# Sandwich kernel of two transformer layers: order of the rotated keys' and queries' transfers, of GpSimd's power, and of the second sequence's norm

**Trace summary.** The page is one execution under the profiler, slowest core; times in us unless marked ns, Lnnn a source line. Parts: engine busy times, 40 slices in busy tenths (PEclk is TensorE's granted clock), DMA queues, the critical chain, the costliest instruction groups (busy, mean ns, idle before and its releaser), DMA issues.

```text
span 2107.4 us, 31897 instructions
## 1 busy us (share of the span) xinstructions
PE 1917.6 (91%) x12224; PEld 1199.5 (57%) x12224; DVE 1281.6 (61%) x3097; ACT 1132.0 (54%) x2141; POOL 269.0 (13%) x401
## 2 busy tenths in 40 slices
PE   3978999989999899988999999998999989998687
PEld 1656666446664566636765466645666456663334
DVE  3862676457673685746765576745857368563633
ACT  1833654647536474375645566464753657436162
POOL 4021010030101301021010301003010120101001
PEclk7989999999999999999999999999999999999698
DMA  5707000043000610007000250004300070000000
GB/s 161 238 27 199 1 6 1 1 115 106 11 1 1 173 48 11 1 15 205 1 11 1 80 141 6 6 1 128 93 11 1 1 199 22 6 1 1 1 6 6
DMA packets 44769, 107.68 MB, mean 51 GB/s; under 512 B 6077, under 2 KB 7114, under 8 KB 44106
## 3 DMA queue, kind: packets, MB, share of 16 engines
q1 hardware_dynamic: 43946, 103.55, 17.2%
q0 software_dynamic: 672, 2.10, 0.3%
HBM read 61.59 MB, written 44.04 MB: 50 GB/s over the span
## 4 chain that ended last, share of the span: by engine, by line
PE 61%; DVE 13%; ACT 7%; issue 4%; DMA 4%; POOL 3%; SPq 1%; DVEq 0%; POOLq 0%; ACTq 0%
PE ps L694 15%; PE ps L686 13%; PE ps L513 5%; PE ps L522 5%; DMA rotated<-lo 4%; ACT pt L916 4%; PE ps L657 3%; PE ps L498 3%; PE ps L617 3%; PE ps L532 2%; DVE nm L1163 2%; PE ps L499 2%; DVE pb L1119 2%; PE ps L641 1%; DVE nm L1110 1%
## 5 line engine op out<-in xcount | busy, mean ns | idle before, releaser
L926 ACT ACTIVATE hid<-ps,f0b 128x512 f32<-128x512 f32 x288 | 196.1, 688 | 308.4 <-PE ps L686 288.9
L1163 DVE TENSOR_REDUCE nm<-ps 128x4 f32<-128x2048 f32 x128 | 293.1, 2290 | 74.9 <-PE ps L617 74.9
L876 ACT ACTIVATE pb<-ps,nm 128x128 f32<-128x128 f32 (+3 forms) x512 | 268.6, 532 | 121.1 <-DVE nm L1110 120.4
L694 PEld LDWEIGHTS ps<-f0w,hid 128*128 128x128 f32 x2304 | 270.4, 192 | 36.8 <-issue 33.5
L694 PE MATMUL ps<-f0w,hid 128*128 128x128 f32 x2304 | 285.8, 279 | 0.0
L1110 DVE TENSOR_REDUCE nm<-ps 128x1 f32<-128x128 f32 (+3 forms) x512 | 233.2, 485 | 65.7 <-PE ps L499 59.3
L916 ACT ACTIVATE pt<-ps 128x1024 f32<-128x1024 f32 x256 | 239.7, 1023 | 43.4 <-PE ps L645 43.4
L686 PE MATMUL ps<-xta,f0w 128*128 128x512 f32 x504 | 239.3, 606 | 2.2 <-ACT xta L853 2.2
L347 POOL TENSOR_SCALAR rstd<-mv 128x2 f32<-128x2 f32 x128 | 28.0, 219 | 1639.6 <-DVE mv L1052 1638.0
L498 PE MATMUL ps<-ks,qs 128*128 128x128 f32 (+3 forms) x512 | 204.4, 401 | 0.0
L1269 DVE SCALAR_TENSOR_TENSOR acc<-ps,comb,acc 128x128 f32<-128x128 f32 x416 | 116.9, 344 | 136.3 <-PE ps L694 136.1
(11 more groups left out here) (153 smaller groups left out, 2608.5 us busy)
## 6 DMA issues: line engine op xcount, KB each, us to landing
qs<-rotated SPq DMA_DIRECT2D x128, 256.0 KB, 4.9
rotated<-hi SPq DMA_DIRECT2D x40, 512.0 KB, 6.2
rotated<-lo SPq DMA_DIRECT2D x40, 512.0 KB, 7.0
ks<-rotated SPq DMA_DIRECT2D x64, 256.0 KB, 6.3
f0w<-f0w SPq DMA_DIRECT2D x2, 2304.0 KB
x<-x SPq DMA_DIRECT2D x8, 256.0 KB, 2.6
f1w<-f1w SPq DMA_DIRECT2D x2, 1024.0 KB
out<-x POOLq DMA_DIRECT2D x8, 256.0 KB, 2.4
```

What stands on the lines that cost most here:

```text
L694: last = pe.matmul(ps[:, y_bank(k, b, e), m * P:m * P + P], hid[e % 2][:, f, m * P:m * P + P], g["w2"][:, e, f, :], start=(f == 0), stop=( ...
L876: act.activation(pb[:, h % 2, SEG[i]:SEG[i] + n], ps[:, u % 4, 0:n], ACT.Exp, bias=nm[:, u % 8:u % 8 + 1], accum_out=sums[:, h % 2, i:i + ...
L926: act.activation(hid[e % 2][:, m, :], ps[:, 4 + u % RING, :], ACT.Gelu_apprx_tanh if k == "b" else ACT.Gelu, bias=g["b1"][:, e, m:m + 1]). ...
L1163: dve.tensor_reduce(nm1[:, i, :, hq], ps[:, 0:GROUPS, :], AX_X, ALU.max, negate=True).then_inc(c_nm, 1)
```

**Starting point.**

| what | value |
|---|---|
| median of three runs | 2111.7 us (2109.43 to 2111.8) |
| profiled execution: its own time | 2109.44 us |
| profiled execution: span | 2107.4 us |
| mean granted TensorE clock | 0.964 of full speed |
| TensorE busy | 1917.6 us (91%) |
| VectorE busy | 1281.6 us (61%) |
| ScalarE busy | 1132.0 us (54%) |
| GpSimd busy | 269.0 us (13%) |
| bytes moved | 107.68 MB, mean 51 GB/s |

**Computes.**

```python
# stage a: grouped attention, 16 query heads over 4 key heads, 64 wide, causal, with rotary embedding
q = (x @ Wq).reshape(B, T, 16, 64).transpose(0, 2, 1, 3)
k = (x @ Wk).reshape(B, T, 4, 64).transpose(0, 2, 1, 3)
v = (x @ Wv).reshape(B, T, 4, 64).transpose(0, 2, 1, 3)
q, k = _apply_rope(q, cos, sin), _apply_rope(k, cos, sin)
att = softmax(where(mask, q @ k.T / sqrt(64), -inf))
return (att @ v).transpose(0, 2, 1, 3).reshape(B, T, 1024) @ Wo
# stage b: 8 experts of 512 units, the best two by softmax of the router's logits, and a shared one, gelu
sel_w, sel_idx = top_k(softmax(xf @ router_w.T + router_b), 2)
return shared_out + sum_e comb[:, e] * _ffn(xf, w1[e], b1[e], w2[e], b2[e])
# stage c: attention with 16 heads, 8 wide, no mask, no output projection
# stage d: router of two layers, 4 experts of 512 units, the best two by softmax over all four
```

**Change tried.** The second sequence's input is read at the start into x2, which is free until then, and its norm runs inside the first attention (VectorE at heads 13 and 14, TensorE's transposes ahead of its last two projection steps). The keys come back in two portions: head 0 ahead of the first query group, heads 1 to 3 behind the writes of the second query pair (p = 2); TensorE's head 0 waits for the first portion and head 4 for the rest. On GpSimd the router's power stands ahead of the sums of pair 3 instead of pair 4, and the first norm's root ahead of the selection matrices. TensorE waits for the first residual ahead of the second sequence's projections. The functions of GpSimd move up unchanged but for phase_a.

```diff
@@ -242,6 +242,10 @@
         FFN = {"b": dict(n=E0 + 1, routed=E0, w1=f0w1, b1=f0b1, w2=f0w2, b2=f0b2, rb=r0b),
                "d": dict(n=E1, routed=E1, w1=f1w1, b1=f1b1, w2=f1w2, b2=f1b2, rb=r1b2)}
 
+        def src_of(k, b):
+
+            return x2 if (k, b) == ("a", 1) else SRC[k]
+
         def xt_bank(k, b):
 
             if k == "a" or k == "c" and isinstance(b, int) and b == NSEQ - 1:
@@ -282,28 +286,36 @@
             sp.dma_start(ident[:], io["ident"]).then_inc(s_ident, 16)
             for name, dst in FIRST:
                 sp.dma_start(dst if name in ("cos", "sin") else dst[:], io[name]).then_inc(s_w, 16)
+            sp.dma_start(x2[:], x_dram[1]).then_inc(a_in1, 16)
 
             def a_rope(b):
 
                 if not (isinstance(b, int) and b == 0):
                     sp.wait_ge(res_done["a"], b)
                     sp.dma_start(x0[:], x_dram[b]).then_inc(a_in, 16)
+                def keys(heads, landed):
+                    for r in range(4):
+                        src = rotated[0, r // 2, :, r % 2, :].rearrange("(h j) t -> j h t", j=HALF)[:, heads, :]
+                        rows = slice(HALF * r, HALF * r + HALF)
+                        swapped = slice(HALF * ((r + 2) % 4), HALF * ((r + 2) % 4) + HALF)
+                        sp.dma_start(ks1[rows, heads, :].bitcast(F32), src).then_inc(landed, 16)
+                        sp.dma_start(ks2[swapped, heads, :].bitcast(F32), src).then_inc(landed, 16)
+
                 for p in range(1 + NG):
                     sp.wait_ge(a_hi, 5 * b + p + 1)
                     sp.dma_start(rotated[p, 0], hi[:, p % 2].bitcast(F32)).then_inc(a_scr, 16)
                     sp.wait_ge(a_lo, 5 * b + p + 1)
                     sp.dma_start(rotated[p, 1], lo[:, p % 2].bitcast(F32)).then_inc(a_scr, 16)
+                    if p == 2:
+                        keys(slice(1, KV0), a_kst)
                     sp.wait_ge(a_scr, 160 * b + 32 * p + 32)
-
+                    if p == 0:
+                        keys(slice(0, 1), a_kst0)
+                        continue
                     for r in range(4):
                         src = rotated[p, r // 2, :, r % 2, :].rearrange("(h j) t -> j h t", j=HALF)
                         rows = slice(HALF * r, HALF * r + HALF)
-                        if p == 0:
-                            swapped = slice(HALF * ((r + 2) % 4), HALF * ((r + 2) % 4) + HALF)
-                            sp.dma_start(ks1[rows, :, :].bitcast(F32), src).then_inc(a_kst, 16)
-                            sp.dma_start(ks2[swapped, :, :].bitcast(F32), src).then_inc(a_kst, 16)
-                        else:
-                            sp.dma_start(qs[rows, 4 * (p - 1):4 * p, :].bitcast(F32), src).then_inc(a_qst[p - 1], 16)
+                        sp.dma_start(qs[rows, 4 * (p - 1):4 * p, :].bitcast(F32), src).then_inc(a_qst[p - 1], 16)
 
             a_rope(0)
             for name, dst in LATER:
@@ -322,6 +334,71 @@
+            def norm_scale(which, b):
...
+            def phase_a(a, k, n, c):
+
+
+                norm_scale(k + "i", n)
+                a_rope(a, 0, NG - 1)
+                routing(k, n)
+                a_rope(a, NG - 1, 1 + NG)
+                if k == "b":
+                    norm_scale("bo", n)
+                norm_scale("ci", c)
+
+            pool.wait_ge(s_const, 4 + E0)
+            norm_scale("ai", 0)
             pool.memset(sel[:].bitcast(F32), 0.0).then_inc(s_const, 1)
             pool.wait_ge(s_const, 5 + E0)
             pool.wait_ge(s_ident, 16)
@@ -340,74 +417,10 @@
...
-            def norm_scale(which, b):
...
-            def phase_a(a, k, n, c):
-
-
-                norm_scale(k + "i", n)
-                a_rope(a, 0, NG)
-                routing(k, n)
-                a_rope(a, NG, 1 + NG)
-                if k == "b":
-                    norm_scale("bo", n)
-                norm_scale("ci", c)
-
-            norm_scale("ai", 0)
             pool.wait_ge(s_w, 16 * len(FIRST))
             a_rope(0, 0, 1 + NG)
+            norm_scale("ai", 1)
             norm_scale("ao", 0)
-            norm_scale("ai", 1)
             pool.wait_ge(s_wf, 16 * len(LATER))
@@ -482,6 +495,8 @@
                 if h == 0:
                     pe.wait_ge(a_prod, 5 * b + 5)
                     pe.wait_ge(a_v, 2 * b + 2)
+                    pe.wait_ge(a_kst0, 16 * KSTACK_DMAS * b + 16 * KSTACK_DMAS)
+                if h == H0 // KV0:
                     pe.wait_ge(a_kst, 16 * KSTACK_DMAS * b + 16 * KSTACK_DMAS)
                 if h % 4 == 0:
                     pe.wait_ge(a_qst[h // 4], 16 * QSTACK_DMAS * b + 16 * QSTACK_DMAS)
@@ -564,6 +579,9 @@
                         project(range(2, H0 // 2 - 2))
                     if s == H0 + 1:
                         pe.wait_ge(a_yt, (H0 // 2) * b + H0 // 2 - 1)
+                if b == 0:
+                    pe.wait_ge(a_pt, H0)
+                    to_channels("a", 1)
                 project((H0 // 2 - 2,))
                 pe.wait_ge(a_yt, (H0 // 2) * b + H0 // 2)
                 project((H0 // 2 - 1,))
@@ -825,7 +843,7 @@
                 a_pair(0, p)
             a_scores(0, 0)
             a_main(0)
-            to_channels("a", 1)
+            pe.wait_ge(res_done["a"], 1)
             phase_a(1, "b", 0)
             bridge(1, None)
             for i in range(1, NSEQ - 1):
@@ -1030,11 +1048,16 @@
 
         @block.vector
         def _(dve):
-            CH = {"a": 2 + 4, "b": 2 + 16 + 4, "c": 2 + 1, "z": 1 + 4, "d": 2 + 15 + 4}
+            CH = {"s": 2 + 4, "a": 2 + 4, "b": 2 + 16 + 4, "c": 2 + 1, "z": 1 + 4, "d": 2 + 15 + 4}
             done = {}
 
+            def key_of(k, b):
+
+                return ("s", 0) if (k, b) == ("a", 0) else (k, b - 1) if k == "a" else (k, b)
+
             def link(k, b, ins):
 
+                k, b = key_of(k, b)
                 done[k] += 1
                 ins.then_inc(chain[k], 1)
                 dve.wait_ge(chain[k], CH[k] * b + done[k])
@@ -1053,12 +1076,14 @@
                     last.then_inc(stats[which], 1)
 
             def norm_in_stats(k, b):
-                done[k] = 0
-                if k == "a":
+                done[key_of(k, b)[0]] = 0
+                if k == "a" and b == 1:
+                    dve.wait_ge(a_in1, 16)
+                elif k == "a":
                     dve.wait_ge(a_in, 16 * b + 16)
                 else:
                     dve.wait_ge(res_done["abcd"["abcd".index(k) - 1]], b + 1)
-                norm_stats(k, k + "i", b, lambda t: SRC[k][:, t, :])
+                norm_stats(k, k + "i", b, lambda t: src_of(k, b)[:, t, :])
 
             def norm_in_scale(k, b):
                 if k == "b" and not (isinstance(b, int) and b == 0):
@@ -1066,7 +1091,7 @@
                 for h, half in enumerate(HALVES):
                     dve.wait_ge(rs_ready[k + "i"], 2 * b + h + 1)
                     for t in range(NB)[half]:
-                        last = dve.tensor_scalar(xn[:, t, :], SRC[k][:, t, :], mv[:, t, 0:1], rstd[:, t:t + 1],
+                        last = dve.tensor_scalar(xn[:, t, :], src_of(k, b)[:, t, :], mv[:, t, 0:1], rstd[:, t:t + 1],
                                                  ALU.subtract, ALU.mult)
                     last.then_inc(xn_ready[k], 1)
 
@@ -1085,6 +1110,7 @@
                     link(own, b, last)
                     last = dve.tensor_tensor(new[:, half], old[:, half], into[:, half], ALU.add)
                 last.then_inc(res_done[k], 1)
+                own = key_of(own, b)[0]
                 assert done[own] == CH[own], (own, done[own])
 
             def a_rotate(b, p):
@@ -1124,7 +1150,7 @@
                 dve.wait_ge(a_y_ps, (H0 // 2) * b + j + 1)
                 dve.tensor_copy(yt[:, j, :], ps[:, 7, :]).then_inc(a_yt, 1)
 
-            def a_main(b, c):
+            def a_main(b, k, c):
 
 
                 for s in range(1, H0 + 1):
@@ -1136,13 +1162,14 @@
                         a_maxima(b, s, (2, 3))
                     if s >= 4 and s % 2 == 0:
                         a_values(b, (s - 4) // 2)
-                    if c is not None and s == H0 - 3:
-                        norm_in_stats("c", c)
-                    if c is not None and s == H0 - 2:
-                        norm_in_scale("c", c)
+                    if s == H0 - 3:
+                        norm_in_stats(k, c)
+                    if s == H0 - 2:
+                        norm_in_scale(k, c)
                 a_values(b, H0 // 2 - 1)
 
             def a_out(b):
+                dve.wait_ge(a_in, 16 * b + 16)
                 norm_stats("a", "ao", b, lambda t: ps[:, t, 0:C])
                 norm_out_scale("a", b, lambda t: ps[:, t, 0:C], tmp, x0, x1)
 
@@ -1317,7 +1344,7 @@
                     piece(k, n, what, e, m)
                 if k == "b":
                     b_out(n)
-                a_main(a, c)
+                a_main(a, "c", c)
 
             def experts_and_attention(k, b, c):
 
@@ -1367,9 +1394,8 @@
             rope(0)
             a_maxima(0, 0, range(NB))
```

(27 more changed lines are left out.)

**Predicted.** TensorE is busy 91% of the span, so a gain must come out of its waits: 2 + 5.5 + 6.4 + 5.6 + 6 x (2.1 + 1.8) = 43 us, so about 2069 us; predicted 2070 us, range 2060 to 2084.

**Effect.** The kernel now needs 2.8% less time.

The changed kernel takes 2050.92 us in the median of four runs (2050.15 to 2056.42); the kernel before takes 2110.81 us beside it. The ratio is 0.9722, 95% interval 0.9704 to 0.9741: 59.9 us less, faster than the forecast range of 2060 to 2084 us. The profiled execution took 2050.15 us, its span is 2048.1 us, 59.3 us under the span of before.

What follows compares the result with a forecast made beforehand.

Steps and rivals of the forecast that it cites:

- the term for the six later sequences: Six later sequences: TensorE's listed waits of 2.1 us for queries and 1.8 us for routing weights go, 6 x (2.1 + 1.8).
- The power on GpSimd: Power ahead of the fourth pair's sums: routing weights come before TensorE asks for them, 1.8 us in each of six sequences.
- The second sequence, 13.5 us forecast: After the first attention: the 7.9 us TensorE gap goes, and the second sequence's GELU wait of 5.6 us.
- up to 3 us for this in one gap: Gap after the first attention: the clock after a shorter gap could add up to 3 us, not in the 43 us.
- The first sequence, 6.0 us forecast: First sequence: 2 us from GpSimd's earlier root, 5.5 us from reordered transfers, less about 1.5 us for VectorE's norm.
- The danger that was named: Late key heads delay the second query group; head 4 waits over 5.4 us in eight sequences, near 2116 us; given little.

**Why the time fell by 60 us and not by 43.**

The forecast had the right direction and waits that did go, but its time, 2070 us with a range of 2060 to 2084, lies above the measured 2050.9 us. The step that failed is the term for the six later sequences: it priced each of them by TensorE's listed waits for queries and router weights, and put nothing for what stands behind them, ScalarE's wait for the landing of the third pair (the second group of query heads, on its way to DRAM; the projections of a sequence, rotated by cosine and sine, go there in five such pairs).

**Main cause of the outcome.** The third pair lands earlier, since 1.5 MB of reads (three of the four key heads) no longer stand ahead of it on the queue. In the kernel before, the first head's transposes start 6.3 us behind the start of ScalarE's last split, which waits for this landing, in the first sequence and in each of the six later ones. With the change that split starts 6.2 us earlier in a later sequence (30.0 instead of 36.1 us behind the expert stage's transposes), and a later sequence is 6.1 us shorter. With the transfers reordered alone the kernel took 2076.5 us, 34.6 us less. With the three late key heads read ahead of the third pair's writes, and everything else of the change in place, it took 2110.7 us: nothing was left of the 59.9 us, though the listed waits for queries and weights in the later sequences stayed away, and the 6.3 us were back. In that run the second sequence kept 7.6 us, mostly of the early norm, and the six later ones were 1.4 us longer than in the kernel before, as the third pair landed 1.2 us later in them than there. So the place of these 1.5 MB, behind the third pair, carries the gain; the early norm has its 7 us without it, the power nothing.

**The later sequences, 3.9 us each forecast, 6.1 measured: the failed step.** The forecast took two listed waits, 2.1 us for queries and 1.8 us for the router's weights. Both went: stretches around them got 2.4 and 1.87 us shorter. It left out a third wait behind them, of the first exponentials. The third pair's landing released ScalarE's split of the last pair (6.17 us of waiting in one sequence), behind which stand a 1.28 us table load and the first exponentials; TensorE's next head then crept, 3.23 us up to the transposes for scores that take 1.71 us. The stretch from the first scores to the first transposes shrank by 1.56 us. This wait was spread over four steps, three of them longer by 0.2 us and one by 0.94, so the list of waits shows only 0.77 us of it. The remaining 0.3 us per sequence lie behind the first transposes and were not taken apart. Over six sequences the difference is 13 us.

**The power on GpSimd: counted as a gain of its own, which it is not.** This part of the change computes the router's power earlier on GpSimd, so that TensorE doesn't wait for the router's weights. The forecast added 1.8 us per sequence as that part's own. Alone it was worth nothing: with only the power moved the kernel took 2111.05 us against 2111.11, and the query wait grew from 27.0 to 41.6 us, since TensorE came earlier to a transfer that landed when it did before; the third pair's landing stayed as well, 36.0 us behind the expert stage's transposes against 36.1. Taken out of the finished change, it cost 16.8 us: 2067.75 us. In its profiled execution, 17.9 us longer, some 11 are the waits themselves and 6.4 are two later sequences in which TensorE ran a stretch at the lower clock behind such a wait. Both are true of one line of code; it counts only once the transfer behind it has moved.

**The second sequence, 13.5 us forecast, 16.9 measured.** The gap after the first attention, in which the second sequence was normed, was 7.9 us and is gone, and the projections behind it are 1.2 us shorter. The forecast took off 1.5 us for the norm, which fall into the first sequence. TensorE's one wait of 5.6 us for a GELU, queued on ScalarE behind a split that waited for a transfer, went too, and the stretch with it shrank by 7.6. Both surpluses are mostly clock. Behind the two waits the kernel before ran so (us, busy us of PE, PEld, DVE, ACT, POOL, granted clock, DMA share, GB/s):

```profile
140.03:150.69 10.66, 10.66 (x23) 5.62 (x24) 6.58 (x9) 1.20 (x2) 4.66 (x6) 0.73 0.01 2
183.14:190.10 6.96, 6.92 (x36) 5.58 (x37) 1.16 (x3) 1.84 (x3) 0.00 (x0) 0.74 1.00 285
```

and the changed one behind the shorter gap:

```profile
126.21:135.69 9.48, 9.45 (x22) 4.88 (x23) 7.86 (x17) 1.20 (x2) 5.17 (x7) 0.83 0.13 29
```

All three are mixtures of the levels 1.2 and 2.4 GHz. As an estimate, the second would have lasted 6.96 x 0.74 = 5.2 us at full clock, so 1.8 us of it are the lower clock, and the first against the third gives the 1.2. The Trainium skill, page "TensorE: Matmul & The Clock Gate", section "HAM oscillation — how this bites in real kernels", describes the same pattern: a wait for data makes the array start its next tile at half rate, and half of that throttled time is lost. The trace agrees: 10.66 us at 0.73 and 9.48 us at 0.83 are the same 7.8 to 7.9 us of work at full clock. The forecast had allowed up to 3 us for this in one gap, outside its sum; the two together make 3.0.

**The clock is not the main cause.** TensorE's busy time, in which a lower clock would show, fell by 9.1 us of the 59.3. In the six later sequences of the kernel before, the stretch from the first scores to the first transposes took 8.54 and 8.55 us in two at a granted clock of 1.00 and 8.58 to 8.73 us in four at 0.80:

```profile
722.20:730.80 8.60, 8.58 (x57) 7.52 (x57) 4.33 (x11) 4.69 (x11) 0.00 (x0) 0.80 0.77 212
970.50:979.10 8.60, 7.67 (x56) 6.26 (x56) 4.29 (x11) 4.69 (x11) 0.00 (x0) 1.00 0.77 211
```

TensorE was 8.58 us busy at the lower clock and 7.67 at the full one. The row at 0.80 by itself could be the clock, as TensorE never stood in it. But the end came 6.30 us behind the start of ScalarE's last split in it, and 6.29 us in the other (972.84 to 979.13), so ScalarE set it in both:

```profile
724.50 1.06 ACT L866 ACTIVATE hi<-oab 128x1024 fp32r<-128x1024 f32 x1 [6.70 <-DMA rotated<-lo]
...
730.80 1.31 PE L513 MATMUL ps<-ident,pb 128*128 128x128 f32 x10
```

Where nothing else limits, the clock does cost: one stretch of 9.62 us lasted 12.85 us at 0.73, in the run with the transfers alone.

**The first sequence, 6.0 us forecast, 5.9 measured: right, with two misses that cancel.** The forecast had 2 us from the root on GpSimd ahead of the selection matrices and 5.5 from the transfers, less 1.5 for the norm inside the heads. The first query read came 8.1 us earlier, 1.8 of them from the root, where 7.5 were forecast. Of these 2.1 were lost again: the stretch to the first transposes is 0.5 us longer and the heads behind it 1.6, of which 1.0 came in the run with the transfers alone too, without the norm. So the norm costs some 0.5 us, with it alone 0.8, and not 1.5; what the rest is was not taken apart. With the root back behind the selection matrices the first residual was 2.5 us later (2054.9 us in the median). The early norm alone gave 7.1 us (2104.0 us), where the sum had 7.9 less 1.5.

**The danger that was named did not come.** Head 4 was to wait over 5.4 us for the late keys and the second query group in each of eight sequences, which would have ended near 2112 us (the 2116 given is a slip in the sum); it was given little chance as head 4 comes some 13 us after the first scores. It comes later still: in the fifth sequence 18.8 us after them in the kernel before and 16.7 us in the changed one. No such wait is in TensorE's list in the changed kernel: in five later sequences the first transposes to the next residual take 76.5 to 77.0 us, against 77.03 to 77.05 before. The Trainium skill, page "DMA: Bandwidth & Descriptors", section "Queues, rings and completion order", says that each DMA engine consumes descriptors in ring order. The runs agree: with the same bytes, the third pair landed 9.8 us after the first query read where its writes were issued ahead of the late keys (32.52 to 42.3 us), and 16.1 us after it where they were issued behind them (33.43 to 49.5 us).

**To carry to other kernels.**

Parts of a change along one chain don't add: follow the chain past each wait that you remove to the next release, on the other engines too, and ask what it will then wait for. A wait can hide in many short pauses; compare the time that a known piece of work takes with the same piece elsewhere in the trace. On this kernel's one queue the bytes ahead of a transfer decided when it landed, so where many transfers share a queue, put first what releases most and last what is needed last.

**What the runs showed of the hardware.**

Behind waits of 2 us TensorE at times ran a stretch at the lower clock, and at times not. In the run with the transfers alone a wait of 1.98 to 2.00 us for the router's weights is listed in four later sequences. In the third and the sixth, TensorE did the following work in 9.62 us at full clock, in the fifth and the eighth in 12.85 us at 0.73. So two waits of equal length differ by 3.2 us, and single sequences of one trace scatter by that much where TensorE is the limit.
